# Expert layer of a tower kernel: gates turned and spread in fp32, six w1 products ahead, units in twos from the fourth

**Profile.** How to read it: one execution, slowest core, us unless ns; L and a number is a source line. 1 busy time by engine, 2 the same in 40 slices (tenths; PEclk the granted TensorE clock), 3 DMA queues, 4 the chain that set the end, 5 groups by cost and what they waited for, 6 DMA issues and landing times.

```text
span 1418.3 us, 17090 instructions
## 1 busy us (share of the span) xinstructions
PE 1198.9 (85%) x6082; PEld 503.2 (35%) x6098; DVE 966.0 (68%) x982; ACT 619.6 (44%) x883; POOL 470.5 (33%) x253
## 2 busy tenths in 40 slices
PE   7867899987976789998797778999889686899986
PEld 3322333345422233334542223333453232333354
DVE  4589955764559895676355999567637599856663
ACT  1544443346254435335626443533561734353365
POOL 2379900022007990002100898000310199700030
PEclk9979999999988999999898799999999889999999
DMA  9334402320013440232001344023200135302310
GB/s 300 110 106 162 152 28 78 97 68 2 15 49 119 148 163 16 86 99 59 2 15 53 119 160 147 17 91 97 54 1 15 63 135 174 107 27 85 94 39 16
DMA packets 58916, 119.41 MB, mean 84 GB/s; under 512 B 9778, under 2 KB 27090, under 8 KB 58322
## 3 DMA queue, kind: packets, MB, share of 16 engines
q1 hardware_dynamic: 57570, 113.67, 24.4%
q10 hardware_dynamic: 1264, 4.66, 1.2%
HBM read 113.04 MB, written 5.26 MB: 83 GB/s over the span
## 4 chain that ended last, share of the span: by engine, by line
PE 57%; DVE 14%; POOL 11%; ACT 9%; issue 6%; DMA 2%; POOLq 0%; DVEq 0%; SPq 0%; ACTq 0%
PE ps L721 8%; PE ps L713 8%; PE ps L698 8%; DVE scratch L1272 7%; POOL scratch L491 6%; PE ps L562 4%; PE ps L574 4%; PE ps L650 4%; DVE scratch L1261 3%; PE ps L890 2%; PE ps L628 2%; DMA scratch<-c_rows 2%; PE ps L594 2%; ACT work L1031 1%; ACT scratch L1069 1%
## 5 line engine op out<-in xcount | busy, mean ns | idle before, releaser
L491 POOL TENSOR_TENSOR scratch<-scratch 128x1024 f32<-128x1024 f32 x124 | 291.2, 2367 | 323.1 <-DVE scratch L1272 323.1
L650 PE MATMUL ps<-scratch,consts 128*128 128x512 f32 x512 | 255.1, 631 | 15.7 <-POOL scratch L491 15.5
L505 POOL TENSOR_TENSOR scratch<-scratch,rmax 128x1024 f32<-128x1024 f32 x32 | 60.9, 1902 | 544.4 <-DVE rmax L1383 539.7
L1021 ACT ACTIVATE ps<-steps,vec 128x1024 f32<-128x1024 f32 x128 | 143.0, 1117 | 195.3 <-DVE scratch L1272 193.4
L1272 DVE TENSOR_TENSOR_SCAN scratch<-ps,scratch 128x1024 f32<-128x1024 f32 x100 | 225.5, 2279 | 0.5
L1308 DVE TENSOR_TENSOR scratch<-scratch,ps 128x1024 f32<-128x1024 f32 x108 | 131.9, 1221 | 101.9 <-issue 39.2
L628 PE MATMUL ps<-bc,pick 128*128 128x512 bf16 x240 | 83.2, 427 | 122.0 <-DVE scratch L1261 77.8
L1069 ACT ACTIVATE scratch<-ps 128x1024 f32<-128x1024 f32 x108 | 108.8, 1022 | 156.5 <-PE ps L698 156.5
L650 PEld LDWEIGHTS ps<-scratch,consts 128*128 128x128 f32 x512 | 100.9, 203 | 135.7 <-issue 91.1
L1261 DVE TENSOR_TENSOR scratch<-steps,ps 128x1024 f32<-128x1024 f32 x100 | 122.1, 1221 | 33.9 <-PE ps L628 27.9
L698 PE MATMUL ps<-h_odd,w 64*128 64x512 f32 x512 | 138.8, 628 | 3.8 <-ACT scratch L1069 3.8
(11 more groups left out here) (201 smaller groups left out, 1580.7 us busy)
## 6 DMA issues: line engine op xcount, KB each, us to landing
scratch<-c_rows SPq DMA_DIRECT2D x128, 512.0 KB, 3.7
xc<-gate_rows SPq DMA_DIRECT2D x96, 128.0 KB, 2.9
zs<-gate_rows SPq DMA_DIRECT2D x96, 128.0 KB, 2.9
steps<-routed_table SPq DMA_DIRECT2D x128, 64.5 KB, 1.9
decayT<-in_decayT SPq DMA_DIRECT2D x8, 512.0 KB, 7.5
work<-in_table ACTq DMA_DIRECT2D x1, 2064.0 KB, 10.6
routed_table<-work SPq DMA_DIRECT2D x1, 2064.0 KB, 6.4
w<-in_w ACTq DMA_DIRECT2D x4, 512.0 KB, 15.1
```

What stands on the lines that cost most here:

```text
L491: pool.tensor_tensor(hc_slot(k), hs_slot(k), c_slot(k), ALU.mult).then_inc(sem["hc_ready"], 1)
L650: m = mm(ps[:, 6 + c, :], ident, hc_slot(k)[:, c * CH:(c + 1) * CH], start=(n == 0), stop=(n == NS - 1))
L1021: act.activation(banks(dA_bank(k)), dt[:, k // NS, :], ACT.Exp, scale=v("A", k % NS))\
```

**Timings so far.**

| | us |
|---|---|
| median of 3 | 1420.28 (1416.77 to 1420.37) |
| profiled execution, own time | 1420.11 |
| its span | 1418.3 |
| TensorE matmul busy | 1198.9 (85%) |
| VectorE busy | 966.0 (68%) |
| ScalarE busy | 619.6 (44%) |
| GpSimd busy | 470.5 (33%) |

**Reference program.**

```python
logits = jnp.einsum('bsd,de->bse', x, gate_w) + gate_b
probs = jax.nn.softmax(logits, axis=-1)
top_probs, top_idx = jax.lax.top_k(probs, 2)
top_probs = top_probs / jnp.sum(top_probs, axis=-1, keepdims=True)
dispatch = jnp.sum(jax.nn.one_hot(top_idx, n_experts, dtype=x.dtype) * top_probs[..., None], axis=-2)
h1 = jnp.einsum('bsd,edh->bseh', x, w1)
h2 = jnp.einsum('bsd,edh->bseh', x, w2)
hidden = jax.nn.silu(h1) * h2
expert_out = jnp.einsum('bseh,eho->bseo', hidden, w3)
return jnp.einsum('bseo,bse->bso', expert_out, dispatch)

h = _layernorm(h + _L0_ffn_ref(h, ...), axis=-1)   # in the caller
```

**Modification.** The gate bias comes into the logits through a product with a row of ones in PSUM, and VectorE reads the logits there. The gates are formed as pick1 + (pick2 - pick1) * g2, in fp32, without the split into bf16 parts. TensorE turns them with two fp32 transposes behind the fourth w1 product, VectorE copies them to SBUF, and from there they are stored to DRAM. Only the first two units (`GATE_ROWS`) get their gate by a product, now in fp32 in eight pieces; the other 30 by DMA. Six w1 products go ahead instead of eight, the products with the identity that lay the residual into PSUM go behind the second and third of them, units go in twos from the fourth instead of the tenth, and the early half of the second norm moves behind the products of its pair of units.

```diff
-LEAD = 8
+LEAD = 6
+TWO_BANKS = 5
+TURN_AT = 4
-GATE_ROWS = 8
+GATE_ROWS = 2
-GROUPED = 10
+GROUPED = 4
...
-        gates_dram = nc.dram_tensor("gate_rows", (2 * NX, T), F32, kind="Internal").ap()
+        gates_dram = nc.dram_tensor("gate_rows", (2 * NX, NC, HT, P), F32, kind="Internal").ap()
...
-            return 2 * (j % 2) if j < LEAD else 0
+            return 2 * (j % 2) if j < TWO_BANKS else 0
...
-                sp.wait_ge(sem["rows_sb"], at(pair, "rows_sb", NC))
-                sp.dma_start(gates_dram, gate_rows).then_inc(sem["gates_stored"], 16)
+                sp.wait_ge(sem["gatesT_sb"], at(pair, "gatesT_sb", 1))
+                for t in range(HT):
+                    sp.dma_start(gates_dram[:, :, t, :], gatesT[2 * NX * t:2 * NX * (t + 1)])\
+                      .then_inc(sem["gates_stored"], 16)
...
+                mm(ps[:, 6, 0:2 * NT * NX].rearrange("p (a b) -> p a b", b=NX), v("one")[0:1].to_broadcast([1, P]),
+                   gate_row[0:1].unsqueeze(1).to_broadcast([1, 2 * NT, NX]), start=True, stop=True)
...
-                    behind = 2 if j < LEAD else 1
+                    behind = 2 if j < TWO_BANKS else 1
...
-                        pe.wait_ge(sem["silu_ready"], at(pair, "silu_ready", LEAD))
+                        pe.wait_ge(sem["silu_ready"], at(pair, "silu_ready", TWO_BANKS - 1))
...
-                    for g in range(2):
-                        r = g * NX + e
-                        m = mm(ps[D * g:D * g + D, 6 + j % 2, :], pick[:, r:r + 1].to_broadcast([P, D]),
-                               gatesT[:, c * CH:(c + 1) * CH], start=True, stop=True)
+                    for t in range(HT):
+                        for g in range(2):
+                            r = t * 2 * NX + g * NX + e
+                            m = mm(ps[D * g:D * g + D, 6 + j % 2, t * P:(t + 1) * P], ident[:, r:r + 1].to_broadcast([P, D]),
+                                   gatesT[:, c, :], start=True, stop=True)
...
-                for c in range(NC):
-                    mm(ps[:, 4 + c, :], ident, h[1][:, c * CH:(c + 1) * CH], start=True, stop=True)
-                for j in range(LEAD):
+                for j in range(TURN_AT):
                     first(j)
+                    if j in (1, 2):
+                        mm(ps[:, 3 + j, :], ident, h[1][:, (j - 1) * CH:j * CH], start=True, stop=True)
                 pe.wait_ge(sem["gates_ready"], at(pair, "gates_ready", 1))
-                for t in range(NT):
-                    m = mm(ps[:, 6 + t // 4, (t % 4) * P:(t % 4 + 1) * P],
-                           gates4[:, t].rearrange("p r x -> p (r x)"), ident_bf[:, :], start=True, stop=True)
+                for c in range(NC):
+                    m = pe.transpose(ps[:, 7, c * P:(c + 1) * P],
+                                     gates[:, c * 2 * HT:(c + 1) * 2 * HT, :].rearrange("p g e -> p (g e)"), ident)
                 m.then_inc(sem["gatesT_ps"], 1)
+                first(TURN_AT)
                 pe.wait_ge(sem["gatesT_sb"], at(pair, "gatesT_sb", 1))
                 spread_gate(0)
                 spread_gate(1)
+                for j in range(TURN_AT + 1, LEAD):
+                    first(j)
...
-                    if j in (1, 2):
-                        whole_rows(j - 1)
...
+                    expert_out(j - 1)
+                    expert_out(j)
                     if j == NORM_EARLY:
                         norm(1, range(NN // NC))
-                    expert_out(j - 1)
-                    expert_out(j)
...
-                    if j == LEAD - 1:
-                        act.wait_ge(sem["gatesT_ps"], at(pair, "gatesT_ps", 1))
-                        act.activation(gatesT, banks(6), ACT.Copy).then_inc(sem["gatesT_sb"], 1)
-                    if j in (LEAD + 1, LEAD + 2):
-                        c = j - LEAD - 1
-                        act.wait_ge(sem["rows_ps"], at(pair, "rows_ps", c + 1))
-                        act.activation(gate_rows[:, c * CH:(c + 1) * CH], ps[0:2 * NX, 6 + c, :], ACT.Copy)\
-                           .then_inc(sem["rows_sb"], 1)
...
-                then(dve.tensor_tensor(logits[:, :, :], ps[:, 6, 0:G * NX].rearrange("p (a b) -> p a b", a=G),
-                                       gate_row.unsqueeze(1).to_broadcast([P, G, NX]), ALU.add))
+                logits = ps[:, 6, 0:G * NX].rearrange("p (a b) -> p a b", a=G)
...
+                then(dve.tensor_tensor(pick2[:, :, :], pick2[:, :, :], pick1[:, :, :], ALU.subtract))
...
-                then(dve.tensor_scalar(g1[:, :], g2[:, :], -1.0, 1.0, ALU.mult, ALU.add))
-                then(dve.tensor_tensor(pick1[:, :, :], pick1[:, :, :], wide(g1), ALU.mult))
                 then(dve.tensor_tensor(pick2[:, :, :], pick2[:, :, :], wide(g2), ALU.mult))
-                then(dve.tensor_tensor(gates[:, :, :], pick1[:, :, :], pick2[:, :, :], ALU.add))
-                then(dve.tensor_copy(gates4[:, :, 0, :], gates32))
-                then(dve.tensor_tensor(gates_left, gates32, gates4[:, :, 0, :], ALU.subtract))
-                then(dve.tensor_copy(gates4[:, :, 2, :], gates_left))
-                dve.tensor_tensor(gates4[:, :, 3, :], gates_left, gates4[:, :, 2, :], ALU.subtract)\
+                dve.tensor_tensor(gates[:, :, :], pick1[:, :, :], pick2[:, :, :], ALU.add)\
                    .then_inc(sem["gates_ready"], 1)
+                dve.wait_ge(sem["gatesT_ps"], at(pair, "gatesT_ps", 1))
+                dve.tensor_copy(gatesT, ps[:, 7, 0:NC * P].rearrange("p (c k) -> p c k", c=NC))\
+                   .then_inc(sem["gatesT_sb"], 1)
...
-                    if j == NORM_EARLY:
+                    if j == NORM_EARLY + 1:
                         norm(1, range(NN // NC))
```

More of the change, by code:

```diff
@@ L78 @@
     logit_ps=1, top_diff=1, top_silu=1, gates_ready=1, gatesT_ps=1, gatesT_sb=1,
-    h1_ps=FFN_UNITS, silu_ready=FFN_UNITS, gate_ps=GATE_ROWS, rows_ps=NC, rows_sb=NC, gates_stored=16,
-    gate_loaded0=192, gate_loaded1=192, gate_loaded2=192, gate_loaded3=192, x_gated=FFN_UNITS, h2_ps=FFN_UNITS, hidden=FFN_UNITS,
+    h1_ps=FFN_UNITS, silu_ready=FFN_UNITS, gate_ps=GATE_ROWS, gates_stored=16 * HT,
+    gate_loaded0=224, gate_loaded1=224, gate_loaded2=256, gate_loaded3=256, x_gated=FFN_UNITS, h2_ps=FFN_UNITS, hidden=FFN_UNITS,
     expert_ps=FFN_UNITS,
@@ L195, in build_tower @@
         out_sum = scratch[:, 7, 0:(NX + 4) * D // 2].rearrange("p (a b) -> p a b", a=NX + 4)
-        logits, logits2, hit, pick1, pick2, gates = [
+        logits2, hit, pick1, pick2, gates = [
             xc[:, k // 4, (k % 4) * 256:(k % 4 + 1) * 256].rearrange("p (g e) -> p g e", e=NX)
-            for k in range(6)]
+            for k in range(5)]
         m1 = sb("m1", [P, NT * 2])
@@ L203, in build_tower @@
         g2 = sb("g2", [P, NT * 2])
[L204 to L208, removed]
+        gatesT = zs[:, 0, 0:NC * P].rearrange("p (c k) -> p c k", c=NC)
         vb = sb("vb", [P, NW, H // 2, 2, 2, HD])
@@ L287, in first_bank @@
         def first_bank(j):
-            return 2 * (j % 2) if j < LEAD else 0
+            return 2 * (j % 2) if j < TWO_BANKS else 0
         def h2_bank(j):
             return 6 if j > GATE_ROWS and j % 2 else 2
-        gate_rows = xc[0:2 * NX, 0, :]
         def gate_slot(j):
@@ L395, in move @@
                     sp.dma_start(xT[:, :], i["x_next"][:, bass.ts(pair, T)]).then_inc(sem["x_loaded"], 16)
-                sp.wait_ge(sem["rows_sb"], at(pair, "rows_sb", NC))
-                sp.dma_start(gates_dram, gate_rows).then_inc(sem["gates_stored"], 16)
-                sp.wait_ge(sem["gates_stored"], at(pair, "gates_stored", 16))
+                sp.wait_ge(sem["gatesT_sb"], at(pair, "gatesT_sb", 1))
+                for t in range(HT):
+                    sp.dma_start(gates_dram[:, :, t, :], gatesT[2 * NX * t:2 * NX * (t + 1)])\
+                      .then_inc(sem["gates_stored"], 16)
+                sp.wait_ge(sem["gates_stored"], at(pair, "gates_stored", 16 * HT))
                 for j in range(GATE_ROWS, FFN_UNITS):
@@ L404, in move @@
                         sp.dma_start(gate_slot(j)[D * g:D * g + D],
-                                     gates_dram[g * NX + e, c * CH:(c + 1) * CH].partition_broadcast(D))\
+                                     gates_dram[g * NX + e, c].rearrange("t k -> (t k)").partition_broadcast(D))\
                           .then_inc(sem[f"gate_loaded{j % GATE_RING}"], 16)
@@ L685, in _ @@
                     m = mm(ps[:, 6, t * 2 * NX:(t + 1) * 2 * NX], h[1][:, t * P:(t + 1) * P], gate_bd[:, :],
-                           start=True, stop=True)
+                           start=False, stop=True, skip_group_check=True)
                 m.then_inc(sem["logit_ps"], 1)
@@ L729, in spread_gate @@
                         pe.wait_ge(sem["x_gated"], at(pair, "x_gated", j - 1))
-                    if j in (4, 5):
-                        pe.wait_ge(sem["rows_sb"], at(pair, "rows_sb", j - 3))
-                    for g in range(2):
-                        r = g * NX + e
```

(34 more changed lines are left out.)

**After the run.** New time over old: 0.9939, so faster.

The changed kernel takes 1411.98 us (median of 8, 1409.9 to 1417.3) against 1421.14 us (median of 8, 1416.77 to 1423.19): a ratio of 0.9939, with a 95% interval from 0.9919 to 0.9958. It is faster by 0.6%, or 9 us.

The account below looks back on a forecast made before the run. TensorE was taken as the limit in the expert layer. Terms 1.2 + 1.9 + 1.1 - 1.4 - 0.9 gave 1.9 us a pass, about 8 us in four: 1412 us, between 1405 and 1419.

Parts of the forecast that it names:

- The head: Start of the expert layer, gates without addition and splitting: grouped units start near 205.8 instead of 207.0, 1.2 us earlier.
- That the gates wait for TensorE, not for the chain: Expert layer's head: picking ends at 202.25 us, but TensorE turns the gates only behind the eighth w1 product.
- Spreads gone and units in twos: Behind the head: six spreads and two whole-row products go, 1.9 us; units 4 to 9 in twos save 1.1 us.
- The early norm: Behind the later last Silu, a table load of 1.28 us precedes the norm's squares; TensorE waits about 0.9 us.
- The two later w1 products: They fall into a pair of units that had none, costing up to 1.9 us a pass, taken as 1.4.
- The way to the other side: Third gate through DRAM 3 us slower, fp32 spreading 2 us more: each pass loses 3 us, 1432 us; slower 0.08.

**Why the prediction was right, and which terms were off.**

The main cause of the gain is that TensorE gets through the expert layer sooner: from the first logits product to the first product of the attention it takes 97.8 us a pass instead of 100.5, alike in all four passes, 10.7 us in all. Up to unit 10 TensorE gains 4.41 us: 1.7 in the head, where the gates are turned behind the fourth w1 product instead of the eighth and two w1 products are put off, and 2.7 behind it, where spreads are gone and units go in twos earlier. Between there and the attention it gives 1.8 back. The rest of the kernel took 1.5 us more, some 0.4 of it the bias product ahead of the layer. The forecast was 1412 us, faster, from 1.9 us a pass; measured were 1411.98, from 2.7 us a pass less that 1.5. That the total fits to the microsecond is partly luck: three terms were off, by 0.8 us a pass in all, and what the rest of the kernel took, with a median before the change of 1421.14 instead of the 1420.28 at the time of the forecast, happens to make up for most of it.

- **The head.** The forecast had the grouped units starting 1.2 us earlier, with two w1 products fewer behind them. They started 1.7 us earlier (13.39 us after the logits instead of 15.08). The step that was mis-sized is the fp32 spreading: 2 to 3 us were estimated from the output products, 1.9 measured. The gates were ready at 199.33, forecast near 199.2.
- **That the gates wait for TensorE, not for the chain.** This held before the change (ready at 202.25, turned only at 204.29, behind the eighth product). After it, they are ready 0.5 us before the turn. With the chain lengthened by five operations the layer took 101.2 us, more than before the change; 1.75 us of that is TensorE's wait, the rest a lower clock behind it. With three unneeded products in that wait the clock stayed up and the layer took 99.7 us: the later turn alone costs 1.9. So the early turn needs the shorter chain. That the chain alone would have won nothing follows from the times before the change; no run has it alone.
- **Spreads gone and units in twos.** Forecast 1.9 and 1.1 us, 3.0 together; TensorE gained 2.72 there (4.41 less 1.69). A second wait on a Silu, of 0.35 us, which the forecast did not have, is in it. With the units in ones up to the tenth again, the layer took 1.1 us a pass more: that term came out as forecast, and it was not VectorE that set the pace. No run puts the spreads back.
- **The early norm.** Forecast a wait of 0.9 us behind the table load; measured 0.95. The forecast put the norm's new place at nothing otherwise, and that was a miss. With the norm put back ahead of the output products the wait was 2.82 us and the layer 2.4 us longer at full clock, 0.55 more than the longer wait; part of that is a wait on VectorE behind the norm (0.46 us instead of 0.20). The kernel before had the norm in that place, so moving it won about 0.55 us there.
- **The two later w1 products.** Forecast a cost of 1.4 us, and 1.41 measured: with eight products ahead instead of six, TensorE needs 2.36 us less from unit 10 to the attention, and 0.95 of that is the wait at the norm. The reason given, that VectorE limits a pair of units in part, holds too: without w1 products among them the w2 products of such a pair take 2.29 us there, with a wait for VectorE in their midst, and with them 1.72. Of the 4.41 us, 2.61 were left when the attention began: 1.41 and 0.95 spent, 0.56 won by the norm's place (52.41 us for that stretch before the change, 51.85 with eight ahead and the norm moved).
- **The way to the other side.** It was a late third gate through DRAM. Store and load took 8 us from the copy (done at 200.77) to the landing near 208.8, where 6 to 7 had been reckoned. VectorE came to that gate at 208.78 and did not wait, but a store and load much longer would have held it up.

What was not in the forecast is TensorE's clock. It did not decide the outcome, as the mean over the span was 0.954 in both kernels, but it weighs in the variants. With eight w1 products ahead and two waits on Silu in the head, a w1 product behind them took 1.95 us instead of 1.06 at a granted clock of 0.66, and the layer 100.2 us. That six ahead is the better number here rests on this and on the waits: the order of the products alone is worth 0.2 us, in favour of eight.

**What to carry to other kernels.**

Once a chain is just in time, a wait on TensorE can cost more than its length: the 1.75 us wait cost 3.4 a pass, and unneeded products in its place brought the layer back by 1.5. When an operation moves, ask what it delays at its old place besides the wait in front of it: the norm's move was worth 0.55 us that a count of TensorE's wait did not show. When a product is moved from one stage to another, write down the work done at a common point, so that the product is not counted in both. Judge a change of half a per cent by the stage that it touches, between two marks in each pass: the rest of this kernel, all but unedited, ranged from 1013.1 to 1029.0 us over the profiles, more than any of these changes was worth.

**What was not expected of the hardware.**

TensorE's granted clock fell behind short waits, and not behind all of them. Behind the 1.75 us wait for the gates the granted clock of five microseconds was 0.66 (0.50, the lower level of 1.2 GHz, in the three microseconds from 203 to 206), and 1.00 when three products filled it. Behind the 2.82 us wait at the norm it fell in the first pass (0.72 over six microseconds) and not in the second (1.00); what sets the two passes apart, no run shows. The Trainium skill, "TensorE: Matmul & The Clock Gate", section "What's actually happening", says that the gate is set "based on how busy the PE has been recently", between 1.2 and 2.4 GHz. The filled wait agrees with that, at 0.66 and 1.00.

The granted clock also goes with times far from the edit. Over the seven profiles the rest of the span goes with the mean granted clock: 1013.1 us at 0.958, 1016.2 and 1017.7 at 0.954, 1019.6 to 1023.6 at 0.948, 1029.0 at 0.945. What in the attention and the last norm decides whether the clock falls there, no run isolates.
